# The token mixer's work beside the edge passes: from two places of a pass to four, in smaller pieces

**Profiler page.** How to read it: one execution, slowest core, us unless ns; L and a number is a source line. 1 busy time by engine, 2 the same in 40 slices (tenths; PEclk the granted TensorE clock), 3 DMA queues, 4 the chain that set the end, 5 groups by cost and what they waited for, 6 DMA issues and landing times.

```text
span 2693.7 us, 39812 instructions
## 1 busy us (share of the span) xinstructions
PE 2195.0 (81%) x11117; PEld 1639.9 (61%) x11117; DVE 1914.1 (71%) x5110; ACT 1445.3 (54%) x4805; POOL 1151.9 (43%) x1131
## 2 busy tenths in 40 slices
PE   6999998957887788888888788888787678873899
PEld 5865554525665666666666666666566557763566
DVE  8956765537877887877888877788787658887121
ACT  5745554535666676675666666676666541110212
POOL 2233344344555555555555555555555401110222
PEclk8999999978899999998999998999998879995899
DMA  6757788986777777776777877777777923330111
GB/s 215 248 211 313 310 294 315 379 297 192 231 230 246 232 225 240 231 240 212 246 246 235 253 228 228 232 249 238 235 245 218 202 88 125 122 120 29 55 53 38
DMA packets 272910, 575.81 MB, mean 214 GB/s; under 512 B 43844, under 2 KB 190644, under 8 KB 266035
## 3 DMA queue, kind: packets, MB, share of 16 engines
q0 software_dynamic: 87280, 367.66, 42.5%
q1 hardware_dynamic: 185411, 205.60, 23.6%
HBM read 403.82 MB, written 169.31 MB: 213 GB/s over the span
## 4 chain that ended last, share of the span: by engine, by line
PE 46%; DVE 22%; issue 12%; DMA 7%; ACT 5%; another core or an unknown queue 4%; POOL 3%; DVEq 1%; SPq 1%; POOLq 0%; ACTq 0%
PE bank L836 9%; PE bank L667 7%; DMA arena<-table,arena 5%; PE bank L802 5%; PE bank L825 5%; PE bank L646 3%; PE bank L978 3%; POOL arena L2182 3%; PE bank L989 3%; ACT arena L1189 2%; DVE arena L1928 2%; PE bank L520 2%; DVE arena L1786 2%; DVE arena L1776 2%
## 5 line engine op out<-in xcount | busy, mean ns | idle before, releaser
L2182 POOL DMA_INDIRECT arena<-table,arena x880 | 878.8, 999 | 707.6 <-PE bank L836 469.2
L1189 ACT ACTIVATE arena<-arena 128x64 f32<-128x64 f32 x3520 | 858.7, 340 | 0.0
L836 PE MATMUL bank<-arena 128*128 128x260 f32 x1760 | 508.1, 430 | 145.6 <-DVE arena L1862 69.2
L836 PEld LDWEIGHTS bank<-arena 128*128 128x128 f32 x1760 | 347.1, 209 | 253.5 <-issue 151.4
L1776 DVE TENSOR_TENSOR arena<-bank,arena 128x512 f32<-128x512 f32 x440 | 301.7, 687 | 248.0 <-DMA arena<-table,arena 116.0
L825 PE MATMUL bank<-arena 128*128 128x256 bf16 x2640 | 352.6, 285 | 19.4 <-DMA arena<-q_parts 11.8
L825 PEld LDWEIGHTS bank<-arena 128*128 128x128 bf16 x2640 | 266.4, 102 | 87.9 <-issue 17.7
L1786 DVE TENSOR_REDUCE arena<-arena 128x16 f32<-128x1024 f32 x220 | 265.9, 1209 | 11.8
L667 PE MATMUL bank<-arena 64*128 64x512 f32 x832 | 211.5, 625 | 26.7 <-DVE arena L1508 18.5
L520 PE MATMUL bank<-arena 128*128 128x128 f32 (+1 forms) x637 | 124.8, 304 | 104.1 <-issue 32.7
L919 PE MATMUL bank<-arena 128*128 128x256 f32 x784 | 187.2, 394 | 14.1 <-DVE arena L1928 14.1
(11 more groups left out here) (293 smaller groups left out, 3070.7 us busy)
## 6 DMA issues: line engine op xcount, KB each, us to landing
arena<-q_parts SPq DMA_DIRECT2D x440, 192.0 KB
arena<-chunk_rel SPq DMA_DIRECT2D x220, 128.0 KB
arena<-table,arena POOLq DMA_INDIRECT x880
xl_and_sum<-arena SPq DMA_DIRECT2D x12, 1024.0 KB
arena<-in_x SPq DMA_DIRECT2D x12, 512.0 KB, 6.5
xn<-arena SPq DMA_DIRECT2D x12, 512.0 KB, 6.4
base<-arena SPq DMA_DIRECT2D x12, 512.0 KB, 4.4
xT<-arena SPq DMA_DIRECT2D x12, 512.0 KB
```

The costliest lines, as they stand in the source:

```text
L836: ins = TE.matmul(bank[b][:, 0:AW], lhsT=so[p % 2][:, c % 2, j, :], rhs=ring[:, c % NR, j, EX0:EX0 + AW], start=j == 0, stop=j == HALF - 1)
L1189: ins = A.activation(seg, seg, ACT.Copy, scale=rows[:, EX0 + h:EX0 + h + 1])
L2182: G.indirect_dma_start(ring[:, i % NR, j, :], None, d_tab_rows[0:N * R, :], bass.IndirectOffsetOnAxis(ap=idxE[:, g, j, c:c + 1], axis=0)). ...
```

**Old kernel.**

| what | value |
| --- | --- |
| time, median of 3 runs | 2694.51 us (2693.32 to 2696.84) |
| profiled execution: time / span | 2694.84 us / 2693.7 us |
| PE matmul busy | 2195.0 us, 81% |
| DVE busy | 1914.1 us, 71% |
| ACT busy | 1445.3 us, 54% |
| POOL busy | 1151.9 us, 43% |
| mean granted clock | 0.919 |

**Computes.**

```python
def _L0_mix_ref(x, Wq, Wk, Wv, Wm, W1, W2, g1, b1, g2, b2):
    q = (x @ Wq).reshape(N, L, H, D)
    ...
    Q = jax.nn.elu(q) + 1.0
    ...
    Z = 1.0 / (jnp.einsum('nlhd,nhd->nlh', Q, K.sum(axis=1)) + ATT_EPS)
    msg = jnp.einsum('nlhd,nhdv,nlh->nlhv', Q, KV, Z) * L
    msg = msg.reshape(N, L, C) @ Wm
    msg = _layernorm(msg, g1, b1)
    h = jnp.concatenate([x, msg], axis=-1) @ W1
    h = jax.nn.relu(h) @ W2
    msg = _layernorm(h, g2, b2)
    return x + msg
...
xn = _layernorm(x, axis=-1)
x = x + _L0_gnn_ref(xn, ..., node_type_4, edge_type_8, src, dst) + _L0_mix_ref(xn[None], ...)[0]
x = x + _L0_ffn_ref(_layernorm(x, axis=-1)[None], ...)[0]
```

**Modification.** The generators now count quarters of a pass: `until(g, q)` yields until quarter q of group g, and a group takes 34 quarters. The pass loops of PE, ACT, DVE and SyncE call them at four places; `expand` and `scatter` are called one chunk at a time and `weigh` half a chunk at a time. On PE the products WQ, W1 and W2 are split, and W2 of a group stands beside the next group's WQ and attention products. The reciprocal root on DVE, in one piece before (a helper with the same three Newton turns), is spread over three places. Bank 6 alone serves WQ, both attention products, the first transposes, WM and the first half of W1; bank 7 alone the second transposes, the second half of W1 and W2. QT has a place of its own over that of y2. In the pass in which ACT makes a group's weights, its four mixer places come first, where one of two did. Below, removed lines are left out where new ones stand for them.

```diff
-MIX_LEAD, MIX_DELAY = 4, 10
+MIX_LEAD, MIX_DELAY, MIX_PERIOD = 8, 20, 34
+AT_WQ, AT_AP, AT_M1, AT_WM, AT_M2, AT_W1, AT_W2 = (0, 1), (5, 6), 9, (12, 13), 19, (22, 23, 25, 26, 28, 29, 31, 32), (2, 4, 7, 8)
...
+    QT = view(lo, CC * MW, "p (c n) -> p c n", c=CC)
     y2 = view(lo, MT * C, "p (t n) -> p t n", t=MT); lo += MT * C
     mT = view(lo, CC * MW, "p (c n) -> p c n", c=CC); lo += CC * MW
     QE = mT
     hT = view(lo, 4 * MW, "p (c n) -> p c n", c=4); lo += 4 * MW
-    QT = hT[:, 2:4, :]
...
-    QB, SB, GB, BG = (0, 1, 5), (2, 3), 4, (6, 7)
+    QB, SB, GB, BG, BH = (0, 1, 5), (2, 3), 4, (6,), (7,)
...
+    def quarters(first):
+        now = -first
+        def until(g, q):
+            nonlocal now
+            while now < g * MIX_PERIOD + q:
+                now += 1
+                yield
+        return until
...
-            def last_product(g, i):
...
+            def last_product(g, part):
+                i, half = divmod(part, 2)
+                n = len(mtiles(g))
+                if i >= n:
+                    return
+                if part == 0:
+                    for o2 in range(2):
+                        b1_, k1_ = psum.at("w1", g, o2)
+                        TE.wait_ge(empty[b1_], k1_)
+                    b, k = psum.take(BH, "w2", g)
+                    TE.wait_ge(empty[b], k - 1)
                 b, k = psum.at("w2", g)
-                for kc in range(4):
+                for kc in (2 * half, 2 * half + 1):
                     ins = TE.matmul(bank[b][:, i * C:(i + 1) * C], lhsT=hT[:, kc, i * P:(i + 1) * P], rhs=W2[:, kc, :],
                                     start=kc == 0, stop=kc == 3)
-                if i == len(mtiles(g)) - 1:
+                if part == 2 * n - 1:
                     ins.then_inc(full[b], 1)
...
+            yield from until(0, 0)
...
-                if g and len(mtiles(g - 1)) > 1:
-                    last_product(g - 1, 1)
-                yield
+                if g < MG:
+                    n = len(mtiles(g))
+                    w = n * P
+                    TE.wait_ge(xTs_in.sem(g), xTs_in.done(g))
+                    b, k = psum.take(BG, "wq", g)
+                    TE.wait_ge(empty[b], k - 1)
+                    for c in range(CC):
+                        yield from until(g, AT_WQ[c])
+                        for kc in range(CC):
+                            ins = TE.matmul(bank[b][:, c * w:(c + 1) * w], lhsT=WQ[:, kc, c * P:(c + 1) * P], rhs=xTs[g % 2][:, kc, 0:w], start=kc == 0, stop=kc == CC - 1)
+                    ins.then_inc(full[b], 1)
+                if g:
+                    for part in range(2):
+                        yield from until(g, AT_W2[part])
+                        last_product(g - 1, part)
+                if g < MG:
+                    for i in range(n):
+                        yield from until(g, AT_AP[i])
+                        if i == 0:
+                            TE.wait_ge(q_elu, g + 1)
+                        b, k = psum.take(BG, "ap", g, i)
+                        TE.wait_ge(empty[b], k - 1)
+                        for c in range(CC):
+                            ins = TE.matmul(bank[b][:, c * (P + HC):(c + 1) * (P + HC)], lhsT=QT[:, c, i * P:(i + 1) * P], rhs=KVX[:, c, :],
+                                            start=True, stop=True)
+                        ins.then_inc(full[b], 1)
+                if g:
+                    for part in (2, 3):
+                        yield from until(g, AT_W2[part])
+                        last_product(g - 1, part)
                 if g == MG:
                     return
...
+                yield from until(g, AT_M1)
                 b, k = psum.take(BG, "m1T", g)
                 TE.wait_ge(empty[b], k - 1)
                 for c in range(CC):
                     for i in range(n):
                         ins = transpose(bank[b][:, c * w + i * P:c * w + (i + 1) * P], xh[:, i, c * P:(c + 1) * P])
                 ins.then_inc(full[b], 1)
                 b, k = psum.take(BG, "wm", g)
                 for i in range(n):
+                    yield from until(g, AT_WM[i])
+                    TE.wait_ge(empty[b], k - 1)
                     for c in range(CC):
                         ins = TE.matmul(bank[b][:, i * C:(i + 1) * C], lhsT=hT[:, c, i * P:(i + 1) * P], rhs=WM[:, c, :],
                                         start=c == 0, stop=c == CC - 1)
                 ins.then_inc(full[b], 1)
+                yield from until(g, AT_M2)
                 bw, kw = psum.at("wm", g)
                 TE.wait_ge(empty[bw], kw)
+                b, k = psum.take(BH, "m2T", g)
                 TE.wait_ge(empty[b], k - 1)
                 for c in range(CC):
                     for i in range(n):
                         ins = transpose(bank[b][:, c * w + i * P:c * w + (i + 1) * P], xh[:, i, c * P:(c + 1) * P])
                 ins.then_inc(full[b], 1)
+                for part, at_ in enumerate(AT_W1):
+                    yield from until(g, at_)
+                    oc, half = divmod(part, 2)
+                    if part == 0:
+                        bm, km = psum.at("m2T", g)
+                        TE.wait_ge(empty[bm], km)
+                    if part % 4 == 0:
+                        b, k = psum.take((BG, BH)[oc // 2], "w1", g, oc // 2)
                         TE.wait_ge(empty[b], k - 1)
+                    for kc in (2 * half, 2 * half + 1):
                         rhs = xTs[g % 2][:, kc, 0:w] if kc < CC else mT[:, kc - CC, 0:w]
                         ins = TE.matmul(bank[b][:, oc % 2 * w:(oc % 2 + 1) * w], lhsT=W1[:, kc, oc * P:(oc + 1) * P], rhs=rhs, start=kc == 0, stop=kc == 3)
+                    if part % 4 == 3:
                         ins.then_inc(full[b], 1)
...
             g, at_ = divmod(p, PG)
             if p < NPAIR:
-                expand(p)
+                expand(2 * p)
+            next(work, None)
+            if p < NPAIR:
+                expand(2 * p + 1)
             if at_ == 0 and 1 <= g <= SG:
                 turn_scores(g - 1)
             if at_ == 1 and 1 <= g <= SG:
                 turn_carry(g - 1)
             next(work, None)
             if p >= SUM_LAG:
-                scatter(p - SUM_LAG)
+                scatter(2 * (p - SUM_LAG))
+            next(work, None)
+            if p >= SUM_LAG:
+                scatter(2 * (p - SUM_LAG) + 1)
             if at_ == 0 and 1 <= g <= SG:
                 turn_ends(g - 1)
             if at_ == 1 and 1 <= g <= SG:
...
         def mix():
+            until = quarters(MIX_LEAD)
+            yield from until(0, AT_WQ[1] + 1)
             for g in range(MG + 1):
+                if g < MG:
+                    yield from until(g, AT_WQ[1] + 1)
+                    n = len(mtiles(g))
+                    w = n * P
+                    b, k = psum.at("wq", g)
+                    A.wait_ge(full[b], k)
+                    if g >= 2:
+                        A.wait_ge(mix_base, g - 1)
+                    both = bank[b][:, 0:CC * w].rearrange("p (c n) -> p c n", c=CC)
+                    A.activation(QE[:, :, 0:w], both, ACT.Exp)
+                    A.activation(QT[:, :, 0:w], both, ACT.Relu).then_inc(empty[b], 1)
+                    yield from until(g, AT_M1 + 1)
+                    b, k = psum.at("m1T", g)
+                    if g:
+                        bh, kh = psum.at("w2", g - 1)
+                        A.wait_ge(full[bh], kh)
+                    A.wait_ge(full[b], k)
+                    A.copy(hT[:, 0:CC, 0:w], bank[b][:, 0:CC * w].rearrange("p (c n) -> p c n", c=CC)).then_inc(empty[b], 1)
                 if g:
+                    yield from until(g, AT_W2[3] + 1)
                     n_before = len(mtiles(g - 1))
                     b, k = psum.at("w2", g - 1)
                     A.wait_ge(full[b], k)
                     A.wait_ge(mix_base, g - 1)
                     A.copy(y2[:, 0:n_before, :], bank[b][:, 0:n_before * C].rearrange("p (t n) -> p t n", t=n_before)).then_inc(empty[b], 1)
+                yield from until(g, AT_M2 - 1)
...
+                    yield from until(g, AT_M2 + 1)
+                    b, k = psum.at("m2T", g)
+                    A.wait_ge(full[b], k)
+                    if g:
+                        bh, kh = psum.at("w1", g - 1, 1)
+                        A.wait_ge(full[bh], kh)
+                    for c in range(CC):
+                        ins = A.activation(mT[:, c, 0:w], bank[b][:, c * w:(c + 1) * w], ACT.Identity, bias=b1T[:, c:c + 1], scale=g1T[:, c:c + 1])
+                    ins.then_inc(empty[b], 1)
                 if g:
+                    yield from until(g, AT_M2 + 2)
                     for i in range(n_before):
                         ins = A.activation(y2[:, i, :], y2[:, i, :], ACT.Identity, bias=shift[:, MT + i:MT + i + 1], scale=rstd[:, MT + i:MT + i + 1])
                     ins.then_inc(y2_normed, 1)
                 if g == MG:
...
                 for o2 in range(2):
```

(146 more changed lines are left out.)

10 lines of the change are left out of this document (removed).

**Effect.** New time over old: 1.0172, so slower.

The changed kernel took 2738.03 us (median of 10 runs, 2723.92 to 2747.7) against 2691.53 us before (10 runs): a ratio of 1.0172, 95% interval 1.0149 to 1.0194, 46.5 us slower.

A forecast was written before the change was run, and what follows sets the result against it. Hand-overs between engines were taken to bound the edge stage: 29 us of PE waits removed less 6 us new gives 23 us in 1200, about 30 us in 1560, so 2694.5 - 30 is about 2665 us, between 2625 and 2705.

The forecast's parts named there:

- engines meeting set the pass: Edge stage, 900 to 2100 us: hand-overs between engines, with no engine full, set the 7.1 us pass.
- the new waits of PE: PE, edge stage: second attention product waiting on bank 6 for DVE's read, plus extra DVE places, 6 us in 1200.
- half of PE's old waits: PE before transposes and attention product: about half of 57.5 us idle, 29 us in 1200, counted as gain.
- the 30 us that the prediction expected: Whole edge stage of 1560 us: net gain of about 30 us, from 23 us in 1200.
- The case for the slow side: Edge stage: longer chain freeing the gather ring, about 2720 us; slower by over 0.2% had chance 0.20.
- one bank in place of two: PSUM, slow case: lengthens the chain freeing the ring; with the mixer places, 1 us more every fourth pass, 55 us.
- the four mixer places ahead of ACT's group weights: ACT, slow case: lengthens the chain freeing the ring; with the single bank, 1 us more every fourth pass, 55 us.
- the extra places on DVE: DVE, edge stage: a cost counted together with the bank 6 wait, 6 us in 1200.
- the slack of DVE: DVE, slow case: spare time hides half of the 55 us delay.

**Why the prediction was wrong.**

The main cause: the two attention products of a group were put into the same PSUM bank at neighbouring places, so PE stood until DVE, at its own next place behind the pass's multiply and score, had read the first, and its clock fell. With the second product moved two places further off, W2's last parts put between the two, and what follows one or two places later, the kernel took 2677.95 us in place of 2738.03; the same later places without the distance gave 2771.37 us. Whether W2's parts between the two, each one place sooner, carry a share was not tested by itself. With that one-bank wait alone put into the old kernel it took 2786.75 us, 3.58% more.

- That engines meeting set the pass, and no full engine, held: all arithmetic is the same, and the time moved from 2678 to 2787 us with the places and banks alone.
- The prediction set the new waits of PE, the one on bank 6 named among them, at 6 us in 1200. This is the step that failed. PE's idle time in front of the attention product rose from 22.4 to 67.6 us, 45.2 us more. The reads are short (0.16, 0.20 and 0.49 us in the timeline), but the sum did not ask when DVE comes to them: the longest stand was 5.42 us, and under 1 us of it was the read.
- It had no term for what a stand does to the clock, and by PE's account that is the larger part: of the 45.2 us between the profiled executions 38.9 are longer busy time of PE (2233.9 against 2195.0 us, with the same matmuls) and 6.3 are more idle time, as PE's other waits shrank. Over 1500 to 1800 us the granted clock fell from 0.93 to 0.89, and W2's matmuls took 431 ns each in place of 384. That the lower clock comes with this wait is shown from both sides: with the two products apart it was 0.915 to 0.923 over the span, against 0.899 to 0.909 in the changed kernel, and with the one-bank wait alone in the old kernel it fell from between 0.915 and 0.928 to between 0.898 and 0.903.
- It counted half of PE's old waits, 29 us in 1200, as removed. In front of the transposes the idle time fell by 11 us only (35.1 to 24.0), and in front of the attention product it grew. With the two products apart the two came to 45.5 us (37.8 and 7.7) against 57.5 before, so 12 us were removed and not 29. The rest of the change does bring something: with the distance the kernel is 0.65% faster than before (0.9909 to 0.9961), some 18 us, below the 30 us that the prediction expected.
- The case for the slow side named two mechanisms, one bank in place of two and the four mixer places ahead of ACT's group weights, and priced them together at 1 us in every fourth pass. The first was right and too small. The second has the other sign: with two of the places put back behind the weights the kernel took 2767.12 us, 1.1% more than the changed one, for ACT waits there for DVE anyway: its idle time in front of the weights rose from 122.0 to 216.3 us in 1200.
- The prediction gave the root's three parts no term of their own, and counted the extra places on DVE as a cost within the 6 us. With the root put back into one piece the kernel took 2771.87 us, some 35 us more; PE's wait for DVE's add before the scatter was 75.8 us against 36.5.
- The case for the slow side also let the slack of DVE hide half of the delay. Spare time did not do that much for PE: it is idle for 18% of the stage, yet one wait of some microseconds per group, 24 times, cost the old kernel 96 us. About a third of the added idle time (an estimated 79 us, of which 52.8 reached PE's total) was made up elsewhere, and 33.5 us of longer busy time at the lower clock came on top.

**What to carry to other kernels.**

When two engines share a bank, price the hand-over by the position of the reader's step in its own program, with everything that stands ahead of it, and not by how long the read takes; two fillings of one bank need a distance in places that covers this. When a schedule is cut finer, test the banks' order by itself: here the finer pieces made the kernel some 18 us faster with the two products of one bank three places apart, and 46.5 us slower with them at neighbouring places. Where PE is the engine that stands, add what its clock costs behind the stand. Small work is well placed just ahead of a wait that the engine has anyway.

**What the runs showed of the hardware that was not expected.**

PE stood from 1606.45 to 1611.88 us. The granted clock was 0.54 in the 4 us stretch from 1608 us, in which it stood, and 0.61 in the next one, in which it was busy throughout, so at the lower level (1.2 GHz) for most of both; it was 1.00 again in the stretch from 1616 us. The price of a stand is thus more than its length: the matmuls behind it took 1.25 us for four against 0.72. In the old kernel with the one-bank wait, the stage's clock was 0.89 to 0.92 in the four 300 us stretches from 900 us, against 0.93 to 0.94 without it; the third of them:

```profile
1500.00:1800.00 300.00, 238.31 (x1243) 184.55 (x1242) 230.07 (x572) 188.84 (x727) 157.60 (x160) 0.90 0.73 225
```
